# A Mamba layer with a gated feed-forward on 8 cores: out-projection weights requested a little earlier, and TensorE's dense work shifted ahead by 8 units in tiles 0 to 3

## The chip, the cores and the metric

One Trainium2 chip, 8 cores. Each core computes one of the 8 sequences of the batch, with the same program and without talking to the others. The metric is the device time in microseconds of the slowest core.

## The reference, cut to what matters

For each sequence (4096 tokens, 1024 channels, 2048 inner channels, 16 states):

```python
xz = x @ in_proj_w.T;  u, z = split(xz)            # 2 x 2048 channels
u = silu(causal depthwise conv(u, 4 taps))
x_dbl = u @ x_proj_w.T;  dt_in, B = x_dbl[:1], x_dbl[1:17]
delta = softplus(dt_in * dt_w + dt_b)
h = exp(A * delta) * h + delta * B                 # scan over 4096 tokens
y = sum_n(h * B) + u * D
x = layernorm(x + (y * silu(z)) @ out_w.T + out_b)
xr, xk = mu * x + (1 - mu) * x_prev                # two mixes
x = layernorm(x + sigmoid(xr @ W_r.T) * (relu(xk @ W_k.T)**2 @ W_v.T))
```

## The kernel before

Time is cut into 8 **chunks** of 512 tokens, the 2048 inner channels into 16 **tiles** of 128. The program of every engine is a loop over slots (c, m): chunk c, tile m, g = 16 c + m. Each slot does the state part of its tile, and beside it a share of dense work of the neighbouring chunks: the input projection and convolution of chunk c + 1, and the out-projection and feed-forward of chunk c - 1.

State part of tile g, in 8 pairs p: TensorE makes the exponents `p_e` (`exponents`), ScalarE the decays `s_dec` (`decay`), VectorE two scans `s_hall` (`scans`), GpSimd the products `s_hb` with B (`times_h`), TensorE sums them over states in `p_Y` (`state_sum`). After pair 7, one slot later, VectorE multiplies `p_Y` by delta (`times_delta`, L1335), TensorE adds u * D (`skip`) and VectorE multiplies by silu(z) (`gate`, L1342). The exponents of tile g + 1 come from rows that GpSimd splits (`split`, L1517), SP stores to `dl_rows` (`rows_out`) and reads back as `s_x` (`rows_in`).

Dense work is a generator of jobs in fixed order (`jobs_of`): in tile 0 `z` and `out` 0,0; in tiles 1 to 3 two `out` jobs and `z`; in tile 4 `u` 0, `u` 1, `conv` 0, `conv` 1, the last `out` job, `z`. In `out` q,h, q is a quarter of the output columns and h a half of the tokens. A unit is one matmul of 512 columns: `u` and `z` are 8 units, `conv` 4, `out` 20.5 (16.5 of weights and 4 that add x). TensorE's program (at the end of `tensor_program`) places it between the steps of the state part: `upto(share)` runs dense work until `begin + share * max(PACE, end - begin)` units are spent, PACE = 50, and never beyond `given`. In tile 0, `given` holds back job `out` 0,0 until after `upto(0.3)`. The order of one slot is: sum 6, exponents 0, `upto(0.05)`, sum 7, `upto(0.1)`, exponents 1, `upto(0.17)`, `skip`, `upto(0.18)`, exponents 2, `upto(0.28)`, exponents 3, `upto(0.3)`, sum 0, `upto(0.32)`, sum 1, `upto(0.4)`, sum 2, exponents 4, `upto(0.56)`, sum 3, `upto(0.58)`, exponents 5, `upto(0.66)`, exponents 6, `upto(0.75)`, sum 4, `upto(0.85)`, exponents 7, `upto(0.9)`, sum 5, `upto(1)`. Sums 6 and 7 and `skip` belong to the tile before.

What jobs wait for: `out` with even q for weights in `s_wb` (1 MB), odd q in `s_wkb`; for q > 0 the x rows in `s_xm`, loaded in tile 1. `conv` e waits for its diagonals `s_cd` (requested in the same tile, `load_cd`) and for `u_copy` e of ScalarE, which in tile 4 comes after the second exponential for e = 0 and after the third and `delta_exp` for e = 1. `u` of the next chunk waits for `s_win` and `s_xbf`.

SP's queue executes one request after the other, in the order of `slot(c, m)`: `rows_in(g + 1, 0)`, `load_wx(g + 1)`, in tile 0 `load_out_even(0)` and `load_out_odd(1)`, and others; `rows_out(g + 2)` comes near the end of a slot.

Of the kernel before, what the change touches and what calls it, by code (L numbers as in the profile page):

```python
# [28 lines left out]
LAST = NCH - 1  # L29
# [7 lines left out]
def live(c):  # L37
    return 0 <= c < NCH


def jobs_of(c, m):

    jobs = []
    ahead = live(c + 1) and 4 <= m <= 11
    behind = live(c - 1)
    e = 2 * m - 8
    if live(c + 1) and m == 12:
        jobs += [("xp", c + 1)]
    if live(c + 1) and m == 13:
        jobs += [("xb", c + 1)]  # L50
    if ahead:
        jobs += [("u", c + 1, e), ("u", c + 1, e + 1)]
    if behind and m in (6, 7):
        jobs += [("xk", c - 1, 4 * m - 24), ("xk", c - 1, 4 * m - 23)]
    if behind and 1 <= m <= 3:
        jobs += [("out", c - 1, m - 1, 1), ("out", c - 1, m, 0)]
    if behind and 8 <= m <= 11:
        jobs += [("k", c - 1, 2 * m - 16)]
    if behind and m >= 12:
        jobs += [("r", c - 1, m - 12, 0), ("r", c - 1, m - 12, 1)]  # L60
    if ahead:
        jobs += [("conv", c + 1, e), ("conv", c + 1, e + 1)]
    if behind and m == 4:
        jobs += [("out", c - 1, 3, 1)]
    if 0 <= c * KE + m + 1 < TILES:
        jobs += [("z", c * KE + m + 1)]
    if behind and m == 0:
        jobs += [("out", c - 1, 0, 0)]
    if live(c + 1) and m == 13:
        jobs += [("xt", c + 1)]  # L70
    if behind and 8 <= m <= 11:
        jobs += [("k", c - 1, 2 * m - 15)]
    if behind and m >= 12:
        jobs += [("v", c - 1, m - 12, 0), ("v", c - 1, m - 12, 1)]
    if behind and m in (6, 7):
        jobs += [("xk", c - 1, 4 * m - 22), ("xk", c - 1, 4 * m - 21)]
    if behind and 8 <= m <= 11:
        jobs += [("xr", c - 1, 2 * m - 16), ("xr", c - 1, 2 * m - 15)]
    return jobs


UNITS = {"out": 20.5, "xk": 2, "xr": 2, "k": 8, "xp": 16, "xb": 4, "xt": 4, "r": 8, "v": 8, "u": 8, "z": 8, "conv": 4}
# [19 lines left out]
def build_program():  # L102
# [104 lines left out]
    def sem(name):  # L207
        return es.enter_context(nc.semaphore(name))
# [21 lines left out]
    d_wb = sem("d_wb")  # L230
# [62 lines left out]
    def wb_v(c, i):  # L293
        return (c * 6 + i + 1) * 16
# [8 lines left out]
    def full(*key):  # L303
        return pe_bank[JOB[key] % ND], JOB[key] // ND + 1
# [94 lines left out]
    def sync_program(sync):  # L399
        w = Waits(sync)  # L400
# [10 lines left out]
        def rows_out(g):  # L411
            sp = s_sp
            w.wait_ge(g_split, g + 1)
            if g >= 2:
                for h in range(2):
                    w.wait_ge(d_x[h], 32 * (g - 1))
            rows = dl_rows[g % 2]
            sync.dma_start(out=rows[:, 0:4], in_=sp[:, :, 1:TC + 1]).then_inc(d_rows, 16)
            sync.dma_start(out=rows[:, 4:8:2], in_=sp[:, 0:4:2, 1:TC + 1]).then_inc(d_rows, 16)
            sync.dma_start(out=rows[:, 5:8:2], in_=sp[:, 1:4:2, 0:TC]).then_inc(d_rows, 16)  # L420
# [51 lines left out]
        def slot(c, m):  # L472
# [19 lines left out]
                w.wait_ge(d_win[e % 2], (c * 8 + e // 2) * 16)  # L492
                sync.dma_start(out=s_win[e % 2][:], in_=win_bf[e]).then_inc(d_win[e % 2], 16)

            def load_out_even(q):
                if q:
                    w.wait_ge(*full("out", c - 1, 0, 1))
                elif c >= 2:
                    w.wait_ge(*full("r", c - 2, 3, 1))
                w.wait_ge(d_keep_w, KE * 16)  # L500
                w.wait_ge(d_cast_o, 8 * 16)
                if wb_v(c - 1, q // 2) > 16:
                    w.wait_ge(d_wb, wb_v(c - 1, q // 2) - 16)
                sync.dma_start(out=s_wb[:], in_=wout_bf[q]).then_inc(d_wb, 16)

            def load_out_odd(q):
                if q == 3:
                    w.wait_ge(*full("out", c - 1, 1, 1))
                elif c >= 2:
                    w.wait_ge(*full("v", c - 2, 3, 1))  # L510
                    w.wait_ge(d_wk[0], wk_v(c - 1, 0) - 16)
                    w.wait_ge(d_wk[1], wk_v(c - 1, 0) - 16)
                w.wait_ge(d_keep_w, KE * 16)
                w.wait_ge(d_cast_o, 8 * 16)
                if 2 * c - 2 + q // 2:
                    w.wait_ge(d_wko, (2 * c - 2 + q // 2) * 16)
                sync.dma_start(out=s_wkb[:], in_=wout_bf[q]).then_inc(d_wko, 16)
# [40 lines left out]
                rows_in(g + 1, 0)  # L558
                load_wx(g + 1)
            if post and m == 0:  # L560
                load_out_even(0)
                load_out_odd(1)
            if m == 0 and 0 <= c - 1 < LAST:
                if c >= 2:
# [56 lines left out]
                                   ).then_inc(d_xm[tb], 16)  # L621
            if 0 <= g + 2 < TILES:
                rows_out(g + 2)
            if post and m == 1:
                load_out_even(2)
            if post and m == 2:
                load_out_odd(3)
            if c == NCH and m == 0:
# [18 lines left out]
    def tensor_program(pe):  # L647
        w = Waits(pe)
# [176 lines left out]
        def v_plus_x1(c, q, h):  # L825
            w.wait_ge(v_rv, ev(c, 8, 2 * q + h))
            for tb in (2 * h, 2 * h + 1):
                i = mm(bank("v", c, q, h)[:, tb % 2 * 256:tb % 2 * 256 + 256], s_ident[:],
                       xm(c)[:, tb, q * 256:(q + 1) * 256], False, True)
                if tb == 2 * h + 1:  # L830
                    i.then_inc(pe_vx, 1)
                yield 2
# [4 lines left out]
        def added(m, c):  # L837
            return (c - 1, m - 13) if m >= 13 else (c - 2, 3) if m == 0 else (-1, 0)

        def dense():  # L840
            for c, m in SLOTS:
                rc, rq = added(m, c)
                if 0 <= rc < LAST:
                    yield from v_plus_x1(rc, rq, 0)
                done, waiting = 0, 0 <= rc < LAST
                for key in jobs_of(c, m):
                    for n in job[key[0]](*key[1:]):
                        yield n
                        done += n
                        if waiting and done >= 6:  # L850
                            waiting = False
                            yield from v_plus_x1(rc, rq, 1)
                if waiting:
                    yield from v_plus_x1(rc, rq, 1)

        def units(c, m):
            n = sum(UNITS[key[0]] for key in jobs_of(c, m))
            if live(c - 1) and c - 1 == LAST:
                n -= 4 * sum(key[0] == "out" for key in jobs_of(c, m))
            return n + (8 if 0 <= added(m, c)[0] < LAST else 0)  # L860
# [13 lines left out]
        def state_sum(g, p):  # L874
            if p == 0 and g:
                w.wait_ge(v_gate, g)
            w.wait_ge(g_hb, g * NP + p + 1)
            hb = s_hb[(g * NP + p) % 3]
            mm(p_Y[:], group_sel(p), hb[:, 0, :], p == 0, False)
            mm(p_Y[:], group_sel(NP + p), hb[:, 1, :], False, p == NP - 1).then_inc(pe_sum, 1)  # L880

        def skip(g):
            if g >= 2:
                w.wait_ge(d_dd[g % 2], g // 2 * 16)
            else:
# [3 lines left out]
            mm(p_Y[:], s_dd[g % 2][:], s_u[g // KE % 2][:, g % KE, :], False, True  # L889
               ).then_inc(pe_skip, 1)  # L890

        w.wait_ge(v_pre, 1)
        run, spent, given, begin, end = dense(), 0, 0, 0, 0

        def upto(share):
            nonlocal spent
# [2 lines left out]

        for c, m in SLOTS:  # L900
            g = c * KE + m
            held = UNITS["out"] if m == 0 and live(c - 1) else 0
            given += units(c, m)
            begin, end = end, given
            given -= held

            def next_e(k):
                if 0 <= g * NP + 2 + k < TILES * NP:
                    exponents(g * NP + 2 + k)

            if 1 <= g <= TILES:
                state_sum(g - 1, 6)
            next_e(0)
            upto(0.05)
            if 1 <= g <= TILES:
                state_sum(g - 1, 7)
            upto(0.1)
            next_e(1)
            upto(0.17)
            if 1 <= g <= TILES:  # L920
                skip(g - 1)
            upto(0.18)
            next_e(2)
            upto(0.28)
            next_e(3)
            upto(0.3)
            given += held
            if live(c):
                state_sum(g, 0)
            upto(0.32)  # L930
            if live(c):
                state_sum(g, 1)
            upto(0.4)
            if live(c):
                state_sum(g, 2)
            next_e(4)
            upto(0.56)
            if live(c):
                state_sum(g, 3)
            upto(0.58)  # L940
            next_e(5)
            upto(0.66)
            next_e(6)
            upto(0.75)
            if live(c):
                state_sum(g, 4)
            upto(0.85)
            next_e(7)
            upto(0.9)
            if live(c):  # L950
                state_sum(g, 5)
            upto(1)
# [693 lines left out]
```

## Time and profile before

| | |
|---|---|
| median of 3 runs | 3237.9 us (3233.84 to 3241.01) |
| profiled execution, its own time | 3249.79 us |
| span of its slowest core (core 0) | 3248.2 us |
| spans of the 8 cores | 3220.5 to 3248.2 us |
| busy: VectorE, GpSimd, TensorE, ScalarE | 88%, 83%, 80%, 75% |

The busy share tells how full an engine is over the whole span; a wait matters only where the waiting engine is on the chain that sets the end. In the rows, PE is TensorE's matmuls, DVE VectorE, ACT ScalarE, POOL GpSimd, SPq the queue of SP. A timeline row reads: start in us, duration in us, engine, line, operation, output <- inputs, shape, count, and in brackets the idle time before it and what ended it. A row of busy times by stretch reads: from:to, length, busy us (instructions) of TensorE's matmuls, its weight loads, VectorE, ScalarE and GpSimd, TensorE's granted clock (1.00 for 2.4 GHz, 0.50 for 1.2 GHz), share of the DMA engines, GB/s; its sum row adds the lengths and the busy times. A row of issues reads: output <- input, queue, operation, count, KB each, median us from issue to landing. All rows are of core 0 unless the group names another. In chunk 5, tile 0 starts at 2011.6, tile 1 at 2034.7, tile 2 at 2058.7, tile 4 at 2103.3 and tile 5 at 2125.6.

### The profile page before, as it was taken

Reading aid. Unit: us, or ns where it says so; the run is one execution under the profiler, and the core shown is the slowest. Engines: PE = TensorE matmul, PEld = TensorE weight load, DVE = VectorE, ACT = ScalarE, POOL = GpSimd, SP = SyncE. Lnnn points to the kernel's source line nnn. Section 1 sums busy time; section 2 is a strip of 40 time slices with the busy share of each in tenths; the row PEclk is TensorE's granted clock in tenths of the full one; section 3 lists DMA queues with packets and bytes.
Section 4 is the critical chain, followed back from the end, with each engine's and each line's share of the span. In section 5 each row is a group of like instructions: output and inputs, shape, how many; then the busy total and the mean of one; then the engine's idle time right before and its main releaser. Section 6 shows DMA issues by size and latency. Waiting matters only on the chain.

```text
span 3248.2 us, 51371 instructions; the slowest of 8 cores (3220.5 to 3248.2 us)
## 1 busy us (share of the span) xinstructions
PE 2589.4 (80%) x12640; PEld 1269.3 (39%) x12640; DVE 2868.4 (88%) x2956; ACT 2423.7 (75%) x3828; POOL 2695.0 (83%) x1220
## 2 busy tenths in 40 slices
PE   6457767878887888878888888888888888867786
PEld 2112223433443344433443334433444334432365
DVE  5567888899989999899999999999999999988874
ACT  3546765688877887688877888788877888766745
POOL 1678998889888998899989898989889898988850
PEclk9667877999999999999999999999999999977898
DMA  7778766755485555755566555755466555663450
GB/s 152 183 168 166 185 143 181 201 156 167 142 214 177 176 149 162 201 176 161 157 197 185 169 160 161 218 168 173 142 214 176 172 157 163 199 181 114 127 184 27
DMA packets 417841, 544.39 MB, mean 168 GB/s; under 512 B 45937, under 2 KB 334606, under 8 KB 412626
## 3 DMA queue, kind: packets, MB, share of 16 engines
q1 hardware_dynamic: 404690, 513.76, 53.3%
q0 software_dynamic: 12864, 27.34, 6.1%
q8 instruction: 115, 1.88, 0.3%
q14 instruction: 172, 1.41, 0.2%
HBM read 406.31 MB, written 176.69 MB: 179 GB/s over the span
## 4 chain that ended last, share of the span: by engine, by line
DVE 23%; PE 23%; issue 19%; POOL 14%; ACT 11%; DMA 7%; SPq 2%; DVEq 1%; ACTq 0%; POOLq 0%
DVE s_hall L1327 20%; PE p_d L651 14%; POOL s_hb L1526 10%; PE p_Y L651 5%; ACT s_dec L971 4%; POOL s_sp L1517 4%; PE p_e L651 3%; DMA dl_rows<-s_sp 2%; ACT L971 2%; DMA s_wb<-wout_bf 1%; DVE s_mix L1398 1%; DMA s_wx<-wx_bf 1%; SPq L432 1%; DVE s_stat L1375 1%; ACT L1052 1%
## 5 line engine op out<-in xcount | busy, mean ns | idle before, releaser
L1526 POOL TENSOR_TENSOR s_hb<-s_hall,s_brep 128x1024 fp32r<-128x1024 f32 x1024 | 2396.8, 2365 | 318.2 <-DVE s_hall L1327 255.6
L1327 DVE TENSOR_TENSOR_SCAN s_hall<-s_dec,s_state,p_B 128x512 f32<-128x512 f32 x2048 | 2454.8, 1258 | 125.1 <-ACT s_dec L971 62.0
L971 ACT ACTIVATE s_dec<-p_e 128x1024 f32<-128x1024 f32 x1024 | 1045.7, 1021 | 522.3 <-PE p_e L651 496.8
L651 PE MATMUL p_Y<-s_hb,s_sel 128*128 128x512 f32 x2048 | 823.1, 491 | 220.5 <-POOL s_hb L1526 217.5
L651 PE MATMUL p_e<-s_x,s_wx 64*128 64x512 bf16 x2048 | 425.4, 407 | 280.3 <-ACT s_dec L971 210.5
L651 PEld LDWEIGHTS p_Y<-s_hb,s_sel 128*128 128x128 f32 x2048 | 368.4, 209 | 428.4 <-issue 398.0
L651 PEld LDWEIGHTS p_e<-s_x,s_wx 64*128 64x128 bf16 x2048 | 113.6, 93 | 684.2 <-issue 684.2
L1517 POOL TENSOR_TENSOR s_sp<-s_f,s_sp 128x1026 bf16<-128x1026 f32 x128 | 272.4, 2128 | 97.5 <-ACT s_sp L1009 93.2
L651 PE MATMUL p_d<-s_xbf,s_wz 128*128 128x512 bf16 x1024 | 302.2, 397 | 0.7 <-DVE s_mix L1398 0.2
L651 PE MATMUL p_d<-s_xbf,s_win 128*128 128x512 bf16 x896 | 267.7, 403 | 4.3 <-ACT s_u L1045 2.8
L971 ACT ACT_TABLE_LOAD x128 | 164.2, 1283 | 48.0 <-PE p_e L651 43.1
L1335 DVE SCALAR_TENSOR_TENSOR p_Y<-s_f,p_Y 128x512 f32<-128x512 f32 x128 | 88.0, 687 | 90.6 <-PE p_Y L651 89.6
L651 PE MATMUL p_d<-s_wb,s_u 128*128 128x256 bf16 x960 | 151.0, 296 | 0.0
L651 PE MATMUL p_d<-s_upx,s_cd 128*128 128x512 bf16 x448 | 128.0, 404 | 15.8 <-DMA s_cd<-cd_bf 15.8
L651 PEld LDWEIGHTS p_d<-s_xbf,s_wz 128*128 128x128 bf16 x1024 | 86.5, 100 | 137.5 <-issue 88.2
L651 PE MATMUL p_d<-s_wb,s_mix 128*128 128x256 bf16 x896 | 134.2, 278 | 2.4 <-DVE s_mix L1398 2.4
L1009 ACT ACTIVATE s_sp<-s_f 128x1026 bf16<-128x1026 f32 x128 | 134.7, 1052 | 0.0
L651 PE MATMUL p_d<-s_mix,s_wkb 128*128 128x512 bf16 x448 | 129.5, 393 | 1.4 <-DVE s_mix L1398 1.0
L651 PE MATMUL p_d<-s_wkb,s_kk 128*128 128x256 bf16 x960 | 127.7, 275 | 1.0 <-ACT s_r L1126 1.0
L651 PE MATMUL p_d<-s_wkb,s_u 128*128 128x256 bf16 x896 | 127.0, 278 | 0.0
L1342 DVE TENSOR_TENSOR s_u<-p_Y,s_sz 128x512 bf16<-128x512 f32 x128 | 87.6, 684 | 39.8 <-PE p_Y L651 36.8
L651 PEld LDWEIGHTS p_d<-s_xbf,s_win 128*128 128x128 bf16 x896 | 71.3, 100 | 131.1 <-issue 90.6
(126 smaller groups left out, 2753.2 us busy)
## 6 DMA issues: line engine op xcount, KB each, us to landing
s_x<-dl_rows SPq DMA_DIRECT2D x512, 256.0 KB, 4.7
dl_rows<-s_sp SPq DMA_DIRECT2D x128, 512.0 KB, 3.0
dl_rows<-s_sp SPq DMA_DIRECT2D x256, 256.0 KB, 3.5
s_wz<-win_bf SPq DMA_DIRECT2D x128, 256.0 KB, 6.0
s_wx<-wx_bf SPq DMA_DIRECT2D x128, 256.0 KB, 4.9
s_win<-win_bf SPq DMA_DIRECT2D x112, 256.0 KB, 4.3
s_wb<-wout_bf SPq DMA_DIRECT2D x15, 1024.0 KB, 7.8
s_wkb<-wv_bf SPq DMA_DIRECT2D x30, 512.0 KB, 6.1
```

The lines of the kernel that those rows point to most:

```text
L432: sync.dma_start(out=s_x[64 * b:64 * b + 64, half % 3], in_=rows_of(g)[:, 8 * b + 4 * h:8 * b + 4 * h + 4, :]).then_inc(d_x[h], 16)
L651: return pe.matmul(out, lhsT, rhs, start=first, stop=last, skip_group_check=True)
L971: act.activation(flat(dec_of(P)), p_e[:], AF.Exp).then_inc(a_exp, 1)
L1009: act.activation(s_sp[:, 0:2, 0:TC + 1], delta_log(g % 3), AF.Copy).then_inc(a_cast, 1)
L1052: act.activation(s_sz[g % 2][:], bank("z", g)[:], AF.Silu).then_inc(read_sem("z", g), 1)
L1327: dve.tensor_tensor_scan(out=h_of(g, p)[:, j, :], data0=dec_of(P)[:, j, :], data1=p_B[:], initial=s_state[:, i:i + 1], op0=OP.mult, op1=OP ...
L1335: dve.scalar_tensor_tensor(out=p_Y[:], in0=delta_of(g), scalar=TINY, in1=p_Y[:], op0=OP.add, op1=OP.mult).then_inc(v_dm, 1)
L1342: dve.tensor_tensor(out=u, in0=p_Y[:], in1=s_sz[g % 2][:], op=OP.mult).then_inc(v_gate, 1)
L1375: i = dve.bn_stats(out=s_stat[:, tb, q, :], in_=xm(c)[:, tb, q * 256:(q + 1) * 256])
L1398: dve.scalar_tensor_tensor(out=mixed(way, k)[:, 0:TC], in0=bank(name, c, k)[:], scalar=s_mu[:, 2 - 2 * way, k:k + 1], in1=mixed(way, k)[:, ...
L1517: pool.tensor_tensor(out=sp[:, 2:4, 0:TC + 1], in0=delta_log(g % 3), in1=sp[:, 0:2, 0:TC + 1], op=OP.subtract).then_inc(g_split, 1)
L1526: pool.tensor_tensor(out=s_hb[P % 3][:], in0=h_of(g, p)[:], in1=s_brep[g // KE % 2][:].unsqueeze(1).to_broadcast([128, 2, TC]), op=OP.mult ...
```

## The change

The load of the first quarter of the out-projection's weights moves from the start of tile 0 of a chunk to the end of tile 15 of the chunk before, in SP's queue. And in tiles 0 to 3 of chunks 1 to 7 the target of the dense work lies 8 units further on than the work listed for the tiles so far: tile 0 does 8 units more, tiles 1 to 3 as many as before but 8 units further on in the order, tile 4 does 8 fewer.

```diff
-            def load_out_even(q):
+            def load_out_even(k, q):
                 if q:
-                    w.wait_ge(*full("out", c - 1, 0, 1))
-                elif c >= 2:
-                    w.wait_ge(*full("r", c - 2, 3, 1))
+                    w.wait_ge(*full("out", k, 0, 1))
+                elif k >= 1:
+                    w.wait_ge(*full("r", k - 1, 3, 1))
...
             if post and m == 0:
-                load_out_even(0)
                 load_out_odd(1)
...
             if 0 <= g + 2 < TILES:
                 rows_out(g + 2)
+            if 0 <= c < LAST and m == 15:
+                load_out_even(c, 0)
             if post and m == 1:
-                load_out_even(2)
+                load_out_even(c - 1, 2)
...
+        def lead(c, m):
+            return 8 if 0 <= c - 1 < LAST and m <= 3 else 0
...
-            held = UNITS["out"] if m == 0 and live(c - 1) else 0
-            given += units(c, m)
-            begin, end = end, given
-            given -= held
+            held = UNITS["out"] + lead(c, m) if m == 0 and live(c - 1) else 0
+            listed += units(c, m)
+            begin, end = end, listed + lead(c, m)
+            given = end - held
```

## Rows read from the trace of the kernel before

**Rows 1.** Page, parts 1 and 4: busy times, and the chain by engine.
```profile
PE 2589.4 (80%) x12640; PEld 1269.3 (39%) x12640; DVE 2868.4 (88%) x2956; ACT 2423.7 (75%) x3828; POOL 2695.0 (83%) x1220
...
DVE 23%; PE 23%; issue 19%; POOL 14%; ACT 11%; DMA 7%; SPq 2%; DVEq 1%; ACTq 0%; POOLq 0%
```

**Rows 2.** Waits: engine line waited for: total us, times, longest us.
```profile
DVE p_Y L1335 <- PE p_Y L651: 89.6, 68, 3.8
...
PE p_d L651 <- DMA s_wb<-wout_bf: 18.4, 7, 3.9
```

**Rows 3.** Busy by stretch: tile 0 of chunks 1-7, then tile 1.
```profile
2011.60:2034.70 23.10, 16.89 (x92) 9.26 (x89) 22.93 (x32) 18.72 (x29) 20.17 (x10) 1.00 0.71 218
...
sum 173.50, PE 126.15 PEld 66.57 DVE 158.21 ACT 123.14 POOL 135.57; mean PE 18.02 PEld 9.51 DVE 22.60 ACT 17.59 POOL 19.37
...
sum 169.10, PE 147.19 PEld 84.12 DVE 150.13 ACT 108.17 POOL 156.03; mean PE 21.03 PEld 12.02 DVE 21.45 ACT 15.45 POOL 22.29
```

**Rows 4.** Timeline of SP, chunk 5, tiles 15 to 0.
```profile
2009.28 0.99 SPq L420 DMA_DIRECT2D dl_rows<-s_sp  x1
...
2014.99 0.34 SPq L504 DMA_DIRECT2D s_wb<-wout_bf  x1
```

**Rows 5.** Timeline of TensorE, chunk 5, tiles 0 and 1.
```profile
2022.92 0.27 PE L651 MATMUL p_d<-s_outb,s_sel 68*128 68x256 bf16 x1 [1.30 <-DMA s_wb<-wout_bf]
...
2034.39 0.70 PE L651 MATMUL p_Y<-s_hb,s_sel 128*128 128x512 f32 x2 [1.87 <-POOL s_hb L1526]
2036.71 1.19 PE L651 MATMUL p_Y<-s_hb,s_sel 128*128 128x512 f32 x2 [1.62 <-POOL s_hb L1526]
...
2039.49 1.20 PE L651 MATMUL p_Y<-s_hb,s_sel 128*128 128x512 f32 x2
```

**Rows 6.** Timeline of VectorE, chunk 1, tile 0.
```profile
532.37 9.48 DVE L1327 TENSOR_TENSOR_SCAN s_hall<-s_dec,s_state,p_B 128x512 f32<-128x512 f32 x8 [5.58 <-ACT s_state L978]
```

**Rows 7.** Busy and granted clock, the stretch after the two gaps.
```profile
2036.10:2042.90 6.80, 6.19 (x23) 3.09 (x24) 5.24 (x5) 2.94 (x5) 6.80 (x4) 0.50 0.99 277
```

**Rows 8.** Timelines of GpSimd and VectorE, chunk 5, tile 1.
```profile
2031.89 11.63 POOL L1526 TENSOR_TENSOR s_hb<-s_hall,s_brep 128x1024 fp32r<-128x1024 f32 x5
...
2040.80 0.70 DVE L1335 SCALAR_TENSOR_TENSOR p_Y<-s_f,p_Y 128x512 f32<-128x512 f32 x1 [1.34 <-PE p_Y L651]
...
2043.89 0.69 DVE L1342 TENSOR_TENSOR s_u<-p_Y,s_sz 128x512 bf16<-128x512 f32 x1 [1.22 <-PE p_Y L651]
```

**Rows 9.** Timeline of TensorE, chunk 5, tile 4.
```profile
2109.98 0.38 PE L651 MATMUL p_Y<-s_u,s_dd 128*128 128x512 bf16 x1
...
2113.44 0.39 PE L651 MATMUL p_d<-s_upx,s_cd 128*128 128x512 bf16 x1
```

**Rows 10.** Timeline of ScalarE, chunk 5, tile 4.
```profile
2110.61 0.60 ACT L1036 ACTIVATE s_upx<-p_d 128x512 bf16<-128x512 f32 x1
2111.25 1.02 ACT L971 ACTIVATE s_dec<-p_e 128x1024 f32<-128x1024 f32 x1
...
2112.27 0.80 ACT L987 ACTIVATE s_f<-s_dtin,s_dtb,s_dtw 128x512 f32<-128x512 f32 x1
```

**Rows 11.** SP in tile 4, and issues to landing.
```profile
2107.12 0.86 SPq L483 DMA_DIRECT2D s_cd<-cd_bf  x2
...
s_cd<-cd_bf SPq DMA_DIRECT2D x2, 128.0 KB, 4.7
```

**Rows 12.** Timeline of VectorE, chunk 5, tile 4.
```profile
2110.53 0.69 DVE L1342 TENSOR_TENSOR s_u<-p_Y,s_sz 128x512 bf16<-128x512 f32 x1 [0.17 <-PE p_Y L651]
```

**Rows 13.** TensorE in tile 1, and issues of 2045 to 2049.
```profile
2054.95 0.60 PE L651 MATMUL p_d<-s_xm,s_ident 128*128 128x256 f32 x2
...
s_xm<-xn SPq DMA_DIRECT2D x4, 384.0 KB, 6.7
```

**Rows 14.** Core 1, chunk 6: TensorE in tile 1, VectorE in tile 2.
```profile
2408.25 0.67 PE L651 MATMUL p_d<-s_xm,s_ident 128*128 128x256 f32 x2 [0.97 <-DMA s_xm<-xn]
...
2417.08 1.28 DVE L1327 TENSOR_TENSOR_SCAN s_hall<-s_dec,s_state,p_B 128x512 f32<-128x512 f32 x1 [0.85 <-ACT s_state L978]
```

More of the change, by code:

```diff
@@ L493, in load_win @@
                 sync.dma_start(out=s_win[e % 2][:], in_=win_bf[e]).then_inc(d_win[e % 2], 16)
-            def load_out_even(q):
+            def load_out_even(k, q):
                 if q:
-                    w.wait_ge(*full("out", c - 1, 0, 1))
-                elif c >= 2:
-                    w.wait_ge(*full("r", c - 2, 3, 1))
+                    w.wait_ge(*full("out", k, 0, 1))
+                elif k >= 1:
+                    w.wait_ge(*full("r", k - 1, 3, 1))
                 w.wait_ge(d_keep_w, KE * 16)
                 w.wait_ge(d_cast_o, 8 * 16)
-                if wb_v(c - 1, q // 2) > 16:
-                    w.wait_ge(d_wb, wb_v(c - 1, q // 2) - 16)
+                if wb_v(k, q // 2) > 16:
+                    w.wait_ge(d_wb, wb_v(k, q // 2) - 16)
                 sync.dma_start(out=s_wb[:], in_=wout_bf[q]).then_inc(d_wb, 16)
@@ L890, in skip @@
                ).then_inc(pe_skip, 1)
+        def lead(c, m):
+            return 8 if 0 <= c - 1 < LAST and m <= 3 else 0
         w.wait_ge(v_pre, 1)
-        run, spent, given, begin, end = dense(), 0, 0, 0, 0
+        run, spent, listed, begin, end = dense(), 0, 0, 0, 0
         def upto(share):
```

## The prediction

> **What bounds the kernel now.** I read the totals by engine and the chain first [rows 1]: VectorE is busy for 2868 of 3248 us, and the chain passes from engine to engine (VectorE 23%, TensorE 23%, GpSimd 14%). So a tile costs VectorE's own 21 to 23 us, and what can still move is VectorE's idle time. Next the list of waits [rows 2]: TensorE waits 18.4 us in all for `s_wb`, once in each of the 7 chunks that have an out-projection behind them, and VectorE waits 89.6 us in 68 places for `p_Y`, which TensorE makes. Then I cut chunks 1 to 7 into tiles: one stretch for tile 0 of each chunk, one for tile 1 [rows 3]. The summed length less VectorE's busy time is its idle time: 173.5 - 158.2 = 15.3 us in the seven tiles 0, and 169.1 - 150.1 = 19.0 us in the seven tiles 1. That is the stock from which this change can gain.
>
> **Where these idle times come from.** Tile 0: SP issues three `dl_rows` stores, then the reads of what they wrote, for which it waits until they have landed, and only then `s_wb`, at 2014.99 in chunk 5 [rows 4]; TensorE waits 1.30 us for it and resumes at 2022.92, so it was ready at 2021.6 [rows 5]. In chunk 1 TensorE's exponents come so late after this wait that VectorE stands 5.58 us [rows 6]. Tile 1: at the end of tile 0 TensorE has done its dense work (36.5 units, where the share rule is laid out for 50), idles 1.87 and 1.62 us before the last state sums, and then works at a granted clock of 0.50 (the 1.2 GHz level) from 2036.1 to 2042.9 [rows 5, 7]. VectorE waits 1.34 us before `times_delta` and 1.22 us before `gate` [rows 8]: 2.56 us in this chunk.
>
> **The early load.** It is moved in SP's queue ahead of `rows_in(g+1, 0)`, its wait for `dl_rows`, and `load_wx`. It then follows the third store (2009.28 + 0.99) and is issued near 2010.4, 4.6 us earlier [rows 4]. Its own new wait, for `r` 3,1, is behind SP's wait for the `split` late in tile 15, and that `r` job ends half a tile before. From issue to TensorE's start it took 2022.92 - 2014.99 = 7.9 us; with the stores in flight I take 8 to 10 us: landed by 2018.4 to 2020.4, before 2021.6. So the wait goes. The reads of `s_x` and `s_wx` are now queued behind 1 MB more; they serve the exponents from the end of tile 0 on, over half a tile later, which hides up to the 7.9 us of this load and costs nothing. Gain in tile 0: chunk 1 has 5.6 of the 15.3 us; the rest of the idle follows the wait only where it is over about 1.3 us (chunk 5 with 1.30 us shows 0.17 us idle in its whole tile 0: 23.10 long, 22.93 busy) [rows 3]. Bounds 5 and 13 us; I take 9.
>
> **The 8 units ahead.** In tile 0 the target goes from 36.5 to 44.5 units, so 5 more fall before the last exponents and 2 before a state sum: they fill about 1.6 us of the 1.87 us gap, under cover of it. The 1.62 us gap stays. Of the 2.56 us, 0.3 us before `times_delta` is GpSimd's (the third of its five products ends at 2031.89 + 3/5 of 11.63 = 2038.9 and the two matmuls after it take 0.7, VectorE is ready at 2040.80 - 1.34 = 2039.46), and some 0.2 us stays before `gate`. So 2.05 us hang on the clock (the state sum takes 1.20 us there and 0.70 before [rows 5]), 14 us in seven chunks if it never falls, 0 if the half-filled gap still drops it. Nearer the first: I take two thirds, 10 us. The clock's price is also in the Trainium skill (TensorE: Matmul & The Clock Gate, section Terms): throttled time times the share of pulses withheld. By it a 6.8 us stretch costs 3.4 us, 24 us in seven tiles; the rows have 19.0 us idle in all, so an estimate by that page is too much here and my sum stays with the rows.
>
> In tiles 1 and 2 each target stands where it stood, over 49 units: the work is the same, 8 units further on. `z` then ends before the last exponents, which takes ScalarE's wait before its silu; VectorE did not wait for that, so nothing.
>
> **What stands at the new places.** Two things were not moved with the work.
> First tile 4. The lead of tile 3 is the whole of job `u` 0 of the next chunk. Tile 4 then holds `u` 1 (8 units) and at unit 8 the first matmul of `conv` 0. The call `upto(0.17)` asks for 8.5 units, so this matmul now stands ahead of `skip(g - 1)`; before, it came at unit 16, after `upto(0.3)`, at 2113.44, while `skip` ran at 2109.98, in front of it [rows 9]. It needs two things. `u_copy` 0 of ScalarE comes after its second exponential and starts its last part at 2110.61, 0.60 long: 2111.2 [rows 10]. `s_cd` is issued at 2107.12 and takes 4.7 us at the median: 2111.8 [rows 11]. TensorE gets there where `skip` stands now, near 2110. So it waits 1.8 us; behind it are `skip`, and behind that VectorE's `gate`, at 2110.53 after 0.17 us of idle, so VectorE has nothing to spare there [rows 12]. New `gate` near 2112.4: 1.9 us more of VectorE idle, in chunks 1 to 6 (chunk 7 has no next chunk): 11.4 us. Then `conv` 1, at unit 12 instead of 20, waits for `u_copy` 1, which follows the next exponential, `delta_exp` and a copy (1.02 + 0.80 us [rows 10] and about 0.8 for three copies, after exponents issued at 2112.3): another 2 us of TensorE idle, near 2113.3 to 2115.4. VectorE is covered against this: `conv` 1 delays the fourth exponents, and scans that it has not yet done lie before the decay that they serve. But nothing is left over, and two idle gaps of 2 us are what the clock fell after in tile 1. Cost beyond the 1.9: 0 if the cover holds, the other chunks' measured 2.56 us if tile 1's trouble repeats; I take 1 us. Tile 4: 6 x 2.9 = 17 us, bounds 9 and 27.
> The Trainium skill (TensorE: Matmul & The Clock Gate, section HAM oscillation — how this bites in real kernels) tells of a kernel in which a wait for a load, once in each pass of its loop, brought the low clock back every time. That speaks against this change. If each new wait of tile 4 brought a stretch as long as tile 1's, an estimate by the page's price is 6 x 3.4 = 20 us on top of the 11.4, and the whole would end near 3253; tile 1 of the rows, where such a stretch goes with 2.56 us of idle, bears out the event but not the price.
>
> Second `s_xm`. The x matmuls of job `out` 1,0 came at unit 37 of tile 1, at 2054.95; now at 29, behind the sixth exponents, near 2052.4. The loads are issued from about 2045.5 on, once `skip` and the y stores are through, 0.5 us apart at first, and took 6.7 us at the median [rows 13]: the first two land near 2052 and 2053. So 0.6 us of wait in chunk 5; where the loads take 9 us, 2 to 3 us more. What such a wait does is seen on core 1 in chunk 6: 0.97 us before the x matmul, and in the next tile VectorE stands 0.85 us for ScalarE [rows 14]. TensorE has idle time behind it in most chunks. Bounds 0 and 10 us; I take 3. The second and third weight loads (`load_out_even(2)`, `load_out_odd(3)`) are used 8 units sooner as well (8/50 of a tile, 3.6 us), but are requested at the end of the tile before and, at the 7.9 us of the first, land in the first third of the tile, about when `out` 2,0 or 3,0 now comes up (unit 12.5 of 50); a late one costs like the `s_xm` wait and is inside its bound. The last 8 units of the lead of tile 3 need `s_xbf` of the next chunk, asked for a tile before: nothing in the later chunks, and up to 2 us in chunk 1, inside the same bound.
>
> **The sum.** -9 - 10 + 17 + 3 = +1 us. The profiled execution took 3249.8 us with a span of 3248.2; the median of the runs is 3237.9. So 3251 for such an execution, and 3239 beside the median.
>
> **Rivals.**
> A, forecast: gains of tiles 0 and 1 and the new wait of tile 4 cancel; 3239, with 3232 to 3244 of its own. Chance 0.37.
> B, faster: the clock holds in all tiles 1 (14) and tile 0 gives 13, tile 4 costs 9 to 11 and x nothing: -27 + 10 = -17, 3221 at the far end, 3226 in the middle. For it: the 19.0 and 15.3 us are really there. Against: `conv` 0 before `skip` comes from the order of jobs, not from chance. It decides where tile 4 costs under about 1.9 us a chunk. Chance 0.28.
> C, slower: the new wait before `skip` becomes the bound of tile 4, at 1.9 to 4.5 us a chunk with the low clock behind it: +17 to +27 in six chunks against gains of 12 to 15; 3245 to 3255. It decides from about 3.5 us a chunk. Chance 0.26.
> D, slower through `s_xm`: 10 us in tiles 1 and 2, the rest as in A: 3246. Against: the wait has slack behind it. Chance 0.09.
> The load not being early enough (stores and load share the engines) would leave the 9 us; it is inside A and C.
>
> **How the numbers follow.** 0.2% is 6.5 us, about what a measurement of this kernel can tell from no change. Faster 0.28 (B), same 0.37 (A), slower 0.35 (C and D). The range runs from B's far end, 3221, to C's end, 3256, which leaves out about 2 in 10: executions of B or C whose costs and gains all fall on one side.
>
> **What would show it.** Right: the wait for `s_wb` falls from 18.4 us to under 3; tiles 1 at clock 0.93 to 1.00 and their VectorE idle under 10 us; in tile 4 TensorE waits before `s_upx,s_cd` or before `conv` 1's copies, and VectorE shows 1.5 to 4 us before `gate` in chunks 1 to 6; waits for `s_xm` in more than 2 chunks. Wrong in its steps: `skip` of tile 4 no later than now, or the clock still down at the start of most tiles 1. The whole comes out wrong if `conv` 0 is ready earlier than the rows say (then B), or if the two new gaps of tile 4 bring the low clock each time (then C).

## The result, and the profile after

The change makes the kernel slower: 1.0061 times the time before, 95% interval 1.0035 to 1.0087, or about 20 us; medians of seven runs each 3262.0 us after and 3245.4 us before on the same chips. The predicted 3239 us, "the same", is wrong, and 3262 lies above the range of 3221 to 3256. In some executions one die has a lower granted clock; the ratios leave these out, the medians do not, and where a profiled execution is one of them (the lead alone, and the x rows earlier with the whole change or with the diagonals), the tile sums are those of the other four cores, against the same four before.

The profile after is of core 3, the slowest: span 3259.8 us (execution 3261.3).

```profile
core 0: 3240.3 us, clock 0.919
...
core 3: 3259.8 us, clock 0.916
...
die 0 (median of its cores): 3251.7 us, clock 0.918
die 1 (median of its cores): 3248.7 us, clock 0.915
```

Seven of the eight spans are longer. Core 0's is 7.9 us shorter, but that comes from what lies ahead of chunk 1; within chunks 1 to 7 all eight cores are longer, by 3.4 to 27.3 us. So I cut chunks 1 to 7 of each into tiles (from the first scan of a tile to the first of the next) and took the mean of the eight cores. After less before, in us over seven chunks: tile 0 -3.3, tile 1 -4.1, tile 2 +7.6, tile 3 +0.2, tile 4 +16.6, tile 5 -1.7, the rest +1.8; in all +17.1. Chunk 0, which the change touches only by the load at its end, moves by +0.5. Two places lose, and what two others gain is small.

The waits of core 3 after the change (engine line waited for: total us, times, longest us):

```profile
DVE p_Y L1339 <- PE p_Y L652: 86.0, 74, 3.8
...
DVE s_u L1346 <- PE p_Y L652: 58.0, 64, 6.2
...
PE p_d L652 <- DMA s_cd<-cd_bf: 26.5, 14, 5.3
...
PE p_d L652 <- DMA s_xm<-xn: 17.7, 9, 4.4
...
PE p_d L652 <- ACT s_upx L1040: 12.9, 7, 2.0
...
PE p_d L652 <- DMA s_wb<-wout_bf: 3.5, 2, 2.3
```

The wait for `s_wb` is down to 3.5 us ([rows 2] have 18.4 on core 0; core 3 had 9.4). Two others have grown in its place: `s_cd`, 26.5 to 42.0 us by core (15.3 to 26.0 before, 17.2 on core 3), and `s_xm`, 5.1 to 17.7 us (0 to 4.0 before, none on core 3). `gate` (L1346) waits 58.0 us for `p_Y`, against 45.0 on core 3 before.

**Tile 0.** SP now issues the weights right behind the third `dl_rows` store, ahead of its wait for them; `s_x` follows 3.1 us later (timeline of SP, core 3, chunk 5; answers to [rows 4]):

```profile
2007.90 0.98 SPq L420 DMA_DIRECT2D dl_rows<-s_sp  x1
2009.03 0.63 SPq L504 DMA_DIRECT2D s_wb<-wout_bf  x1
2012.13 1.22 SPq L432 DMA_DIRECT2D s_x<-dl_rows  x2
```

**Tiles 0 and 1 of core 0**, the core of [rows 3]; two stretches and the sum of seven for each (stretch, length, then busy time and count of each engine, granted clock, DMA share, GB/s):

```profile
497.46:526.80 29.34, 22.03 (x100) 11.35 (x99) 20.39 (x18) 14.84 (x22) 23.06 (x11) 0.74 0.88 226
...
1994.14:2017.25 23.11, 18.90 (x108) 10.68 (x106) 22.93 (x32) 18.74 (x29) 20.18 (x10) 1.00 0.74 221
...
sum 167.88, PE 135.90 PEld 75.57 DVE 157.97 ACT 127.33 POOL 142.70; mean PE 19.41 PEld 10.80 DVE 22.57 ACT 18.19 POOL 20.39
```
```profile
1274.56:1297.31 22.75, 19.97 (x110) 10.95 (x109) 21.45 (x23) 14.79 (x23) 21.48 (x10) 0.92 0.96 285
...
2017.25:2040.65 23.40, 20.62 (x116) 11.49 (x115) 21.46 (x24) 15.62 (x24) 21.57 (x10) 0.93 0.87 284
...
sum 161.51, PE 139.53 PEld 76.15 DVE 150.04 ACT 104.22 POOL 149.37; mean PE 19.93 PEld 10.88 DVE 21.43 ACT 14.89 POOL 21.34
```

Tile 0 of chunks 2 to 7 is at VectorE's own time (23.11 long, 22.93 busy), but chunk 1 keeps its loss (29.34). There, on the same core, TensorE no longer waits for the weights but for `x_first` (`s_kk`, the x rows that `out` 0,0 adds), and VectorE stands for the exponential behind it:

```profile
519.30 2.04 PE L652 MATMUL p_d<-s_kk,s_ident 128*128 128x256 f32 x4 [5.16 <-DMA s_kk<-xn]
```
```profile
524.43 5.96 DVE L1331 TENSOR_TENSOR_SCAN s_hall<-s_dec,s_state,p_B 128x512 f32<-128x512 f32 x5 [6.24 <-ACT s_dec L975]
```

Tile 1 of core 0 is mostly at 0.93 where it was mostly at 0.86, and has 11.5 us idle instead of 19.0. The clock still falls, as TensorE's timeline at the border of the two tiles shows (core 0, chunk 5; answers to [rows 5]):

```profile
2016.96 0.70 PE L652 MATMUL p_Y<-s_hb,s_sel 128*128 128x512 f32 x2 [0.20 <-POOL s_hb L1530]
...
2019.28 0.70 PE L652 MATMUL p_Y<-s_hb,s_sel 128*128 128x512 f32 x2 [1.61 <-POOL s_hb L1530]
...
2021.60 1.19 PE L652 MATMUL p_Y<-s_hb,s_sel 128*128 128x512 f32 x2 [0.65 <-POOL s_hb L1530]
```

The 1.87 us gap has shrunk to 0.20, the 1.62 us gap is 1.61, and behind it stands a new one of 0.65; after it the state sum takes 1.19 us, the low level. VectorE waits 0.88 us before `times_delta` and 1.06 us before `gate` (1.34 and 1.22 in [rows 8]).

On core 4 in chunk 6 the same two gaps stand there and the clock holds; it falls at the end of the tile instead, behind a wait of 2.31 us for `s_xm` (TensorE's timeline, then the first 12 us of the tile and its rest, columns as above):

```profile
2389.00 0.71 PE L652 MATMUL p_Y<-s_hb,s_sel 128*128 128x512 f32 x2 [1.62 <-POOL s_hb L1530]
...
2391.32 0.70 PE L652 MATMUL p_Y<-s_hb,s_sel 128*128 128x512 f32 x2 [0.64 <-POOL s_hb L1530]
```
```profile
2387.04:2399.04 12.00, 9.44 (x56) 5.42 (x56) 11.52 (x12) 8.91 (x13) 11.56 (x6) 1.00 0.98 275
2399.04:2409.06 10.02, 7.33 (x37) 3.58 (x37) 10.02 (x13) 5.42 (x10) 10.02 (x5) 0.83 1.04 326
```

So the mean clock of a tile 1 mixes two places. Taken apart, over chunks 2 to 6 of all cores (40 tiles 1): in the first 12 us the clock fell in all 40 before, in 8 of them for half as long as in the other 32; after, it fell in 37, in 35 of them for the shorter time, and held in 3. In the rest of the tile it fell in 2 before and in 18 after.

**Tiles 1 and 2 of core 3, chunk 5** (tile 2 starts at 2056.72). SP, then TensorE, ScalarE and VectorE:

```profile
2043.33 4.16 SPq L619 DMA_DIRECT2D s_xm<-xn  x4
```
```profile
2051.70 0.67 PE L652 MATMUL p_d<-s_xm,s_ident 128*128 128x256 f32 x2 [1.26 <-DMA s_xm<-xn]
2053.26 0.67 PE L652 MATMUL p_d<-s_xm,s_ident 128*128 128x256 f32 x2 [0.89 <-DMA s_xm<-xn]
...
2055.73 1.42 PE L652 MATMUL p_Y<-s_hb,s_sel 128*128 128x512 f32 x2
...
2058.59 0.39 PE L652 MATMUL p_e<-s_x,s_wx 64*128 64x512 bf16 x2
```
```profile
2059.13 1.03 ACT L975 ACTIVATE s_dec<-p_e 128x1024 f32<-128x1024 f32 x1 [3.60 <-PE p_e L652]
```
```profile
2060.33 2.45 DVE L1331 TENSOR_TENSOR_SCAN s_hall<-s_dec,s_state,p_B 128x512 f32<-128x512 f32 x2 [1.18 <-ACT s_dec L975]
...
2064.64 1.28 DVE L1331 TENSOR_TENSOR_SCAN s_hall<-s_dec,s_state,p_B 128x512 f32<-128x512 f32 x1 [0.95 <-ACT s_state L982]
```

This chain is to be read downwards. The x rows are asked for at 2043.33 and land at 2051.56 and 2053.12 (8.2 and 9.3 us); TensorE stands twice, then runs at the low level (state sum 1.42 us); so the exponents at 2058.59 are late, ScalarE stands 3.60 us for them, and VectorE 1.18 and 0.95 us in tile 2. In the seven tiles 2, core 3's VectorE waits 20.7 us, before 0.3 us.

Where the low clock follows the wait, it is the larger part of the loss. In chunks 2 to 6, four tiles 1 waited 1.4 to 2.1 us for `s_xm` and kept their clock at the end: the tile 2 behind was 0.7 to 1.3 us longer than one with no such wait. Four waited 1.6 to 2.2 us and lost it, and there it was 2.5 to 3.0 us longer.

**Tile 4 of core 3, chunk 5** (starts at 2106.35), SP, TensorE, VectorE; answers to [rows 9, 11, 12]:

```profile
2110.11 0.93 SPq L483 DMA_DIRECT2D s_cd<-cd_bf  x2
```
```profile
2114.40 0.38 PE L652 MATMUL p_d<-s_upx,s_cd 128*128 128x512 bf16 x1 [1.42 <-DMA s_cd<-cd_bf]
2114.63 0.38 PE L652 MATMUL p_Y<-s_u,s_dd 128*128 128x512 bf16 x1
...
2118.10 0.59 PE L652 MATMUL p_d<-s_upx,s_cd 128*128 128x512 bf16 x2 [2.01 <-ACT s_upx L1040]
```
```profile
2115.18 0.69 DVE L1346 TENSOR_TENSOR s_u<-p_Y,s_sz 128x512 bf16<-128x512 f32 x1 [1.96 <-PE p_Y L652]
```

The first `conv` matmul now stands ahead of `skip`; it starts when its diagonal has landed (2114.16), `skip` follows at once, and `gate` has waited 1.96 us where it had 0.17 ([rows 12]; every tile 4 of chunks 2 to 6 had 0.16 or 0.17). The row at 2118.10 is `conv` 1, which waits 2.01 us for its copy; six of the seven waits for `s_upx` in the list above stand there, one in each of chunks 1 to 6. Two tiles 4 of core 0, same columns as above:

```profile
1712.73:1737.91 25.18, 18.48 (x98) 8.82 (x97) 21.46 (x23) 16.05 (x28) 20.75 (x10) 1.00 0.48 138
...
2085.14:2112.18 27.04, 20.52 (x97) 9.39 (x95) 21.68 (x23) 16.05 (x28) 20.43 (x10) 0.87 0.44 125
```

Over chunks 2 to 6 of all cores, 40 tiles 4: before all 40 were at clock 1.00, 22.40 us in the mean. After, 20 are at 1.00 with 24.04 us, 7 at about 0.93 with 25.03 us, 13 at about 0.87 with 26.82 us. These groups differ in more than the clock: `gate` waited 2.38, 2.26 and 3.61 us in them. Less this wait, their tiles take 21.66, 22.77 and 23.22 us, so at an equal wait the lower clock costs 1.11 and 1.56 us.

### The profile page after: what moved, and what is told of

It is laid out like the page before. It is cut to its first block, busy times and chain, and to the rows that moved or that the text cites. A ratio compares the mean times of both kernels' runs of the same rounds, so it can differ in the third digit from the quotient of the medians.

```text
span 3259.8 us, 51371 instructions; the slowest of 8 cores (3238.6 to 3259.8 us)
## 1 busy us (share of the span) xinstructions
PE 2593.5 (80%) x12640; PEld 1266.0 (39%) x12640; DVE 2868.6 (88%) x2956; ACT 2428.0 (74%) x3828; POOL 2695.5 (83%) x1220
## 4 chain that ended last, share of the span: by engine, by line
DVE 25%; PE 21%; issue 19%; POOL 14%; ACT 10%; DMA 7%; SPq 3%; DVEq 1%; ACTq 0%; POOLq 0%
DVE s_hall L1331 21%; PE p_d L652 13%; POOL s_hb L1530 10%; PE p_Y L652 5%; POOL s_sp L1521 4%; ACT s_dec L975 4%; PE p_e L652 3%; DMA dl_rows<-s_sp 2%; DMA s_xm<-xn 2%; ACT L975 2%; DVE s_mix L1402 1%; SPq L432 1%; DMA s_cd<-cd_bf 1%; DVE s_stat L1379 1%; DMA win_bf<-s_wkb 1%
## 5 line engine op out<-in xcount | busy, mean ns | idle before, releaser
L652 PE MATMUL p_d<-s_upx,s_cd 128*128 128x512 bf16 x448 | 125.8, 393 | 38.0 <-DMA s_cd<-cd_bf 26.5
L652 PE MATMUL p_d<-s_wb,s_u 128*128 128x256 bf16 x960 | 142.1, 286 | 0.0
L1346 DVE TENSOR_TENSOR s_u<-p_Y,s_sz 128x512 bf16<-128x512 f32 x128 | 87.6, 684 | 60.6 <-PE p_Y L652 58.0
L652 PE MATMUL p_d<-s_xm,s_ident 128*128 128x256 f32 x392 | 120.6, 419 | 17.7 <-DMA s_xm<-xn 17.7
```

Source lines behind the costliest of these rows:

```text
L652: return pe.matmul(out, lhsT, rhs, start=first, stop=last, skip_group_check=True)
L1346: dve.tensor_tensor(out=u, in0=p_Y[:], in1=s_sz[g % 2][:], op=OP.mult).then_inc(v_gate, 1)
```

## The experiments

Two causes were in question: the places to which the lead moves work (theory P), and the early 1 MB load crowding the DMA engines (rival Q). Each ratio is against the kernel before on the same chip, with its 95% interval; tile sums are as above.

**1. The load alone.** `lead` returns 0.

```
         def lead(c, m):
-            return 8 if 0 <= c - 1 < LAST and m <= 3 else 0
+            return 0
```


> Early load of the first weights alone, no lead. Theory P (placement: the loss sits where the lead puts a conv job ahead of skip in tile 4 and the x matmuls ahead of their loads in tile 1): nothing is lost; tile 0 gains 2 to 4 us over seven chunks, tile 4 and tile 2 stay as before; ratio to before 0.997 to 1.000. Rival Q (the early 1 MB load crowds the DMA engines, and x rows, s_cd and the row read-backs land later): most of the 17 us is here already; ratio 1.003 to 1.006, tiles 2 and 4 longer than before.

0.999 (0.9967 to 1.0013); tile 0 -5.1, tile 1 -0.8, tile 2 -1.3, tile 4 -2.0. Q falls: the load by itself costs nothing that can be seen. Its tiles 1 are at 0.86 in all 40 cases of chunks 2 to 6 (23.78 us).

**2. The lead alone.**

```
             if post and m == 0:
+                load_out_even(c - 1, 0)
                 load_out_odd(1)
...
-            if 0 <= c < LAST and m == 15:
-                load_out_even(c, 0)
```

> Lead of 8 units alone, the load where it was. Theory P: all of the loss is here: tile 4 +16 us, tile 2 +7 us over seven chunks, tile 1 -3, tile 0 as before: ratio 1.006 to 1.009, the wait for s_wb back at 8 to 18 us. Rival Q: the loss is gone, ratio 0.998 to 1.001.

1.0101 (1.0059 to 1.0143); tile 0 -2.0, tile 1 +1.7, tile 2 +10.4, tile 4 +16.6 (cores 0 to 3). The whole loss belongs to the lead. Two expectations missed: the ratio is above 1.009, and tile 1 was to gain 3 us. The load alone has -0.8 there and the two together -4.1, so the gain came only with both; why is not shown.

**3. The lead in tiles 0 to 2; 4. seven units in tile 3.** Both put `conv` 0 back behind `skip`.

```
-            return 8 if 0 <= c - 1 < LAST and m <= 3 else 0
+            return 8 if 0 <= c - 1 < LAST and m <= 2 else 0
...
+            return (8 if m <= 2 else 7) if 0 <= c - 1 < LAST and m <= 3 else 0
```


> Early load and lead, but the lead ends with tile 2, so that tile 4 has its old order. Theory P: tile 4 falls back by 16 us over seven chunks, tile 2 keeps its +7, tiles 0 and 1 their -7: ratio 0.998 to 1.002. If tile 4 was slow for another reason (DMA, clock), it stays over 10 us longer than before, ratio 1.004 or more.

> As the changed kernel, but the lead of tile 3 is 7 units instead of 8. The first conv matmul of tile 4 then falls half a unit behind the step ahead of skip, so skip no longer queues behind it. Theory P with the order conv before skip as the cause: VectorE's idle time before gate in tile 4 falls from some 2 us a chunk to under 0.5, tile 4 keeps only what the second conv costs; 8 to 13 of the 16 us come back, ratio 1.001 to 1.004. If the cause is that conv as a whole comes too early for s_cd and the copies, one unit changes little: tile 4 still over +12 us, ratio 1.005 to 1.007.

1.0041 (1.0014 to 1.0069) and 1.004 (1.002 to 1.006). Tile 4 falls from +16.6 to +2.4 and +3.0; tile 2 stays at +7.6 and +8.4. One unit less takes away over 13 us of tile 4: it is the order of `conv` and `skip` that costs, not the amount done ahead. The ratios went down less than the tile sums (+3.9 and +5.2 in all, where 0.4% is 13 us), and run 3's lies above its expectation; that difference is within their intervals, and not explained.

**5. to 7. The x rows earlier.** Blocks 0 and 1 are requested ahead of the y stores and of the next tile's state rows, in the whole change (5), with the lead in tiles 0 to 2 (6), with no lead (7).

```
+            if m == 1 and 0 <= c - 1 < LAST:
+                load_x(0)
+                load_x(1)
             if m == 1 and live(c - 2):
                 store_y(2)
...
             if m == 1 and 0 <= c - 1 < LAST:
-                for tb in range(NT):
...
+                load_x(2)
+                load_x(3)
```


> The whole change, and beside it the x rows of the token blocks 0 and 1 are asked for earlier in tile 1: ahead of the stores of blocks 2 and 3, of the state rows of the next tile and of the diagonal, some 4 us earlier. Theory P: tile 2 is 7.6 us longer over seven chunks because the x matmuls of group 1 wait in tile 1 for these rows; with them earlier the waits for s_xm (5 to 18 us a core) fall under 4 us, tile 2 is at most 2 us longer than before, and tile 4 keeps its +16 us: 1.003 to 1.005 times before. Rival R: tile 2 is long because TensorE has eight units more behind it when tile 2 begins (banks, or the clock), whatever the x rows do; then tile 2 keeps +7 us and the ratio stays at 1.006.

> Early weight load, eight units ahead in tiles 0 to 2 alone, and the x rows of blocks 0 and 1 earlier. Theory P: both losses are gone, the gains of tiles 0 and 1 (8 us) stay: 0.997 to 0.999 times before. Rival R: tile 2 keeps its +7 us: 1.002 to 1.004, as without the earlier x rows (1.0041).

> Early weight load and earlier x rows, nothing ahead. Both theories: without units ahead the x matmuls come behind their rows anyway (0 to 2 waits for s_xm a core before), so the earlier request changes nothing by itself: 0.998 to 1.000, as with the early load alone (0.999). If it is slower, the earlier x rows cost something of their own (the state rows of the next tile are asked for 1 us later).

Run 5: 1.0034 (1.0004 to 1.0065), tile 2 -1.0, tile 4 +15.8 (cores 4 to 7). Run 6: 0.9981 (0.9952 to 1.0009), tile 0 -3.7, tile 1 -5.9, tile 2 -2.5, tile 4 +0.2. Run 7: 0.9974 (0.9952 to 0.9997), tile 0 -3.9, tile 1 -3.0, tile 2 -2.7, tile 4 +0.3. Run 7 came out a little better than the 0.998 expected at best. No core of run 5 has a wait for `s_xm` left. Its timelines of SP and TensorE (core 5, chunk 5, tile 1 from 2025.88; the rows land at 2037.41 and 2038.41):

```profile
2031.38 1.90 SPq L561 DMA_DIRECT2D s_xm<-xn  x2
```
```profile
2042.91 1.13 PE L658 MATMUL p_d<-s_xm,s_ident 128*128 128x256 f32 x4
```

The four x matmuls run as one block with no wait ahead of them. Theory P's second half holds and rival R falls: the late rows were the whole of tile 2's loss. Run 6 also shows what the lead could bring where the clock holds. Its tiles 1 of chunks 2 to 6: 6 at 0.86, 25 at 0.93 with 23.38 us, 9 at 1.00 with 21.95 us. One of the nine, by stretch (core 0, chunk 6) and by VectorE's timeline:

```profile
2363.91:2385.86 21.95, 19.15 (x116) 10.99 (x115) 21.45 (x24) 15.63 (x24) 21.49 (x10) 1.00 0.93 284
```
```profile
2369.02 0.70 DVE L1345 SCALAR_TENSOR_TENSOR p_Y<-s_f,p_Y 128x512 f32<-128x512 f32 x1 [0.34 <-PE p_Y L658]
```

TensorE's timeline has, ahead of this tile's work, the same two gaps after which the clock fell in the change as it was:

```profile
2365.87 0.69 PE L658 MATMUL p_Y<-s_hb,s_sel 128*128 128x512 f32 x2 [1.63 <-POOL s_hb L1536]
...
2368.20 0.71 PE L658 MATMUL p_Y<-s_hb,s_sel 128*128 128x512 f32 x2 [0.66 <-POOL s_hb L1536]
```

All 40 tiles 1 of run 6 have the gap of 1.6 us. What separates the 9 from the others is open. The x rows do not decide it: in the first 12 us of the tile the clock also held in 10 and 15 of 40 in runs 3 and 4, where the rows were late.

**8. The lead in tile 0 alone.**

```
-            return 8 if 0 <= c - 1 < LAST and m <= 3 else 0
+            return 8 if 0 <= c - 1 < LAST and m == 0 else 0
```

> Early weight load, eight units ahead in tile 0 alone: tile 1 has eight units fewer, and from its end on all is where it was before. Theory P: the x matmuls are at their old place, so tile 2 has 0 and tile 4 0 to +1 us; what tile 1 gains from eight units fewer is 4 to 8 us over seven chunks (the clock is at half speed for the same stretch but with less work in it): 0.996 to 0.998 times before. Rival R2: eight units ahead bring nothing in tile 1, as its length is set by the waits at the end of tile 0 and not by its work; then as the early load alone: 0.999.

1.0023 (0.9994 to 1.0052); tile 1 -3.4, tile 2 +9.6, tile 4 +1.2. Expected were 0.996 to 0.998 and tile 2 at 0, and both missed; tile 1 gains less than the 4 to 8 us expected, but more than the load alone (-0.8), against rival R2. Here is why tile 2 lost, in TensorE's timeline (core 0, chunk 5, tile 1 from 2005.70):

```profile
2023.46 0.67 PE L652 MATMUL p_d<-s_xm,s_ident 128*128 128x256 f32 x2 [2.03 <-DMA s_xm<-xn]
2025.33 1.19 PE L652 MATMUL p_d<-s_xm,s_ident 128*128 128x256 f32 x2 [1.20 <-DMA s_xm<-xn]
```

The tile begins eight units ahead and its share rule gives them up only towards its end, so the x matmuls still come up too early, 17.8 us into the tile, and stand 2.03 and 1.20 us. Tile 2 itself had nothing ahead and was long all the same: another mark against rival R.

**9. to 11. The diagonals earlier.** `load_cd(0)` and `load_cd(1)` go from tile 4 to the end of tile 3's queue, in the whole change (9), with the x rows earlier too (10), and that with no lead (11).

```
-            if live(c + 1) and c >= 0 and 4 <= m <= 11:
+            if live(c + 1) and c >= 0 and 5 <= m <= 11:
...
+            if live(c + 1) and c >= 0 and m == 3:
+                load_cd(0)
+                load_cd(1)
             if 0 <= g + 2 < TILES:
                 rows_out(g + 2)
```


> The whole change, and beside it the first two convolution diagonals of the next chunk (s_cd 0 and 1) are asked for at the end of tile 3's queue instead of in tile 4. Theory P: tile 4 is 16.6 us longer over seven chunks because the first convolution, now ahead of the skip product of the gate, waits for its diagonals; with them there, the gate's wait in tile 4 (17 us on core 3) falls to 2 to 5 us and tile 4 is 0 to 5 us longer than before; tile 2 keeps its +8: 1.000 to 1.003 times before. Rival S: the gate waits because TensorE has the convolution's own products and their bank ahead of the skip product, whenever the diagonals come; then tile 4 keeps +10 us or more: 1.004 to 1.006.

> The whole change with both transfers earlier: the x rows of blocks 0 and 1, and the diagonals 0 and 1. Theory P: both losses are gone and the gains of tiles 0 and 1 stay: tile 2 at -2, tile 4 at 0 to +5, in sum -8 to -12 us: 0.996 to 0.999 times before. Rival S: tile 4 keeps +10: 1.000 to 1.003.

> Early weight load and both transfers earlier, no units ahead. It tells what the units ahead are worth once nothing is late for them. Theory P: the lead is worth the 3 us that tile 1 gained in the comparison with and without it (161.9 against 164.8 us), so this is the slower of the two by 0.1%: 0.997 to 0.999. Rival T: the lead is worth nothing or less; then this is as fast or faster than the whole change with both transfers earlier.

Run 9: 1.0009 (0.9984 to 1.0033), tile 4 +4.9, tile 2 +7.5; rival S falls. Of its 40 tiles 4 (chunks 2 to 6), 28 are at 1.00 with 23.43 us and 12 at 0.93 with 24.53; none is at 0.87. `gate` waits 1.76 us in both groups, so the 1.10 us between them is the clock's. What is left is seen in TensorE's timeline and the waits of core 3:

```profile
2093.07 0.38 PE L655 MATMUL p_d<-s_upx,s_cd 128*128 128x512 bf16 x1 [1.21 <-ACT s_upx L1043]
2093.30 0.38 PE L655 MATMUL p_Y<-s_u,s_dd 128*128 128x512 bf16 x1
```
```profile
PE p_d L655 <- ACT s_upx L1043: 21.2, 13, 2.0
```

Of the 13 waits, `conv` 0 has one of 1.21 us in each of chunks 1 to 6, and `conv` 1 one of 2.01 us, as in the change. With the diagonal there, `conv` 0 waits for ScalarE's copy instead, which in the change as it was ended only 0.1 us before the diagonal landed (chunk 5: `s_upx` at 2114.05, `s_cd` at 2114.16). So the two were late together; with one taken away, 1.36 of the 2.71 us a tile (chunks 2 to 6) are left, and a milder fall of the clock.
Run 10: 1.0011 (0.9975 to 1.0047), a miss against 0.996 to 0.999, though the interval reaches it; its tiles (cores 0 to 3) are -6.3, -5.4, -2.9, -0.4, +6.4, and -11.1 in all; tile 4 is above the +5 expected at most. Run 11: 0.9971 (0.993 to 1.0012), tile 4 -4.7, -13.6 in all (-16.2 on cores 0 to 3). By tiles the lead is worth nothing or less, as rival T has it; the two ratios overlap and cannot say.

**12. The x rows earlier, alone**: run 7 with the weight load back in tile 0.

```
             if post and m == 0:
+                load_out_even(c - 1, 0)
                 load_out_odd(1)
...
-            if 0 <= c < LAST and m == 15:
-                load_out_even(c, 0)
```

> The kernel before with the x rows of blocks 0 and 1 earlier and nothing else. Theory P: no x matmul waits for its rows in the kernel before, so this is worth at most the 3 us that tile 1 showed: 0.999 to 1.000; the early weight load then holds the rest of the gain (0.9974 with both). If it comes to 0.997 or 0.998, the gain is that of the x rows and not of the weight load.

1.0003 (0.9982 to 1.0025). Tile 2 -2.6, the rest near 0, -1.3 in all. By tiles the early load holds the rest of run 7's gain (-8.9 in all); the intervals of the two ratios overlap.

The best of the twelve are run 11 and run 7, 0.3% below the kernel before; of these only run 7's interval excludes 1.

## Why the prediction was wrong, step by step

The places were the right ones; two gains and one cost were mis-sized, all to the same side, and behind two of them a step of the mechanism was wrong (the clock in tile 1, the slack behind the x rows): -9 - 10 + 17 + 3 = +1 was predicted, -3.3 - 4.1 + 16.6 + 7.6 = +16.8 was measured.

**Tile 4, +17 (bounds 9 to 27): right.** Measured +16.6. In chunks 2 to 6 it is 2.71 us a tile, against the 1.9 + 1. The clock in half the tiles adds (13 x 1.56 + 7 x 1.11) / 40 = 0.70 us, taken at an equal wait; the other 2.01 us are the wait before `gate`, 2.76 us in the mean where it was 0.16, less 0.58 us that the rest of the tile gives back. The second stop of 2 us, before `conv` 1, came as forecast too. Both causes of the wait, diagonal and copy, are borne out by run 9, the order of the two jobs by runs 3 and 4. The wait before `gate` varied more than the one figure taken for it, from 1.8 to 4.3 us in these tiles and from 6.2 to 8.0 in chunk 1. Rival C's condition, 3.5 us a chunk, was not reached in the mean; the loss came about without it.
The warning of the Trainium skill (TensorE: Matmul & The Clock Gate, section HAM oscillation — how this bites in real kernels) is borne out in half of these tiles: a wait for a load in each pass, and the low clock came back in 20 of 40. By the same page's section Terms a tile of 26.82 us at 0.87 has lost 3.5 us, an estimate; the tiles show 1.56 us at an equal wait.

**Tile 1, -10 (two thirds of 14): the step that failed first.** The price was right: where the clock held (run 6), a tile was 21.95 us against 23.78 us in run 1, 1.83 us for the 2.05 predicted. What failed is the guess how often it holds. The timeline after has the gaps as forecast (0.20 left of 1.87, the other at 1.61), yet the clock fell at the start of 37 of the 40 tiles 1 of chunks 2 to 6, which is one of the prediction's own signs of a wrong step. It fell for a shorter time, and in 18 tiles it fell again at the end, behind the late x rows; in all a tile went from 23.84 to 23.54 us in the mean, 0.30 us. Over half of the 4.1 us is chunk 1's (2.2 us): there four cores that had stood for `x_first` in tile 0 have a tile 1 at 1.00 with 21.2 us. So one gap of two removed was counted as two thirds of the gain, and nothing in the rows of before said so. That the other gap is the reason is not shown either, for the clock held behind the same gaps in 3 tiles here and in 9 of run 6.

**Tile 0, -9 (5 to 13): too large.** The wait went as forecast, and the load by itself brought 5.1. The stock of 15.3 us was read from core 0, where VectorE idled more in tile 0 than on any other core (15.2 us against 8.5 to 13.8 in the traces). In chunks 2 to 7 the mean of the cores had only 2.1 us above 23.1 us a tile, and the change takes all of it. The 5.6 us of chunk 1 were put down to the weights alone; with these in place the x rows of `x_first`, requested behind them, were late next, by 1.6 to 5.6 us, on six of the eight cores (such waits are in run 1 too, up to 5.1 us); VectorE still stands there at least once on each of the six, for 2.2 to 6.8 us. The faults were to price a wait from the slowest core, and not to ask what is late next.

**`s_xm`, +3 (0 to 10): too small.** Measured +7.6, inside the bounds. The place, the wait and the chain through ScalarE to VectorE in tile 2 were forecast. The time from issue to landing was taken at 6.7 us with 9 us as the exception; in chunk 5 of core 3 it was 8.2 and 9.3. "TensorE has idle time behind it in most chunks" was the wrong part: behind the wait came the low clock (state sum 1.42 us; at the end of 18 of 40 tiles 1), and the exponents stood in line behind both. Runs 5 and 6 remove it whole.

The range failed for the same reason as the sum: its upper end put all loss into tile 4 and did not allow small gains and a late x row together. Still open are what decides whether the clock holds behind the same gaps, and the ratios of runs 3, 4 and 10, higher than their tile sums. Chunk 0 is the same in the change and in run 3, yet its mean over the cores differs by 7.5 us between their two profiled executions, so one profile cannot settle 0.2%.

## What to carry to other kernels

Moving work ahead moves its inputs' due times too: for each moved instruction ask what it waits for, and what that one sits in front of. Here one unit too many put a `conv`, whose two inputs were not there yet, ahead of the product that VectorE needs next. Do not book a recovered clock while a gap remains: here the clock held behind the same gaps in some tiles and fell in most. A wait of one or two us for a load costs more than itself when the low clock follows it. And take the idle time that a wait costs from all cores, not from the slowest.

## What the runs showed of the hardware

Filling one of the two gaps ahead of the throttled stretch mostly made it shorter and seldom removed it: in the first 12 us of tile 1 the clock fell in 37 of 40 tiles (40 before), in 35 for the shorter of two times, before in 8. Behind the same two gaps (1.6 and 0.65 us) it held in 3 tiles of the change and in 9 of 40 in run 6. At an equal wait, tiles 4 took 1.1 us more at 0.93 than at 1.00 (in the change and in run 9) and 1.56 us more at 0.87. A 1 MB load put into the flow of tile 15 cost nothing that can be seen (run 1: 0.999). The two diagonals asked for in tile 3 (run 9, core 3, chunk 5) took 11.9 and 10.8 us from issue to landing, against 4.0 and 3.9 us in tile 4 of the change: a transfer that is moved earlier may also become slower, and here it was still in time. The DMA engines were 1.00 busy over the first pair's flight and 0.92 over the second's, so the busy share alone does not tell the two apart.
